# All four streams' chunk scores go to VectorE and GpSimd through a ScalarE copy

## The chip, the cores and the metric

The kernel runs on all 8 cores of one Trainium2 chip, each core on its own eighth of the batch (8 images). The metric is the device time in microseconds of the slowest core. In the profile PE is TensorE (PEld its weight loads), DVE is VectorE, ACT is ScalarE, POOL is GpSimd and SP is SyncE.

## The reference

An image batch of 64 x 64 channels x 32 x 32 goes through a recurrence along diagonals, a bidirectional state-space block over 1,024 tokens, and a small mixture of experts, each added to its input:

```python
x = x + _L0_conv_ref(_gn(x), ...)                 # recurrence over 63 diagonals
t = _to_tokens(x)
t = t + _L1_attn_ref(_ln_t(t), ...)               # two _mamba3, the second on the reversed sequence
t = t + _L1_ffn_ref(_ln_t(t), ...)                # 8 experts, top 2
```

The state-space block works in chunks. What the change touches is its diagonal term, the middle two factors of

```python
Lmat = jnp.exp(_segsum(dAc.transpose(0, 1, 3, 2)))
Y_diag = jnp.einsum('bcln,bcsn,bchls,bcshp->bclhp', Cc, Bc, Lmat, xc)
states = jnp.einsum('bcln,bclh,bclhp->bchpn', Bc, decay_st, xc)
Y_off = jnp.einsum('bcln,bchpn,bclh->bclhp', Cc, prev, jnp.exp(Acs))
```

The scores (Cc times Bc) are one 128x128 matrix for a chunk of a stream, the decays Lmat are four such, one for each of four heads, and their product weighs xc.

## The kernel before

A core first runs the recurrence (up to about 125 us of the profile), then the token part for two images at a time, so four times. For a pair, `front` projects and prepares, and `chunks` runs the state-space block, while the experts of the pair before go beside the next `front`. The kernel takes chunks of 128 tokens (Q), so `chunks` has eight steps (NCH), and in each it handles four streams (NST): two directions times two images. A stream q has the scores in PSUM bank 4, columns 128q to 128q+127, and the exponents of its decays, four heads of 128, in PSUM bank q.

The order on every engine is written out by hand, and semaphores order the engines against one another; `await_(engine, signal, t, n)` waits until a signal has been raised n times for the pair t. For chunk k of a pair:

- PE: `within` (L759, weighted xc, four streams), `states` (L779), `carried` (L768, from the state), then for chunk k+2 `masks` (L724, bf16 matmuls that put minus infinity where needed), `scores` of the first two streams (L744, e=0), `decays` (L731), and `scores` of the other two (e=1). `within` of stream 0 to 2 waits for DVE's multiply, of stream 3 for POOL's. `scores` with e=0 waits until DVE's three multiplies of the chunk before (`m_done`) and ACT's copy (`gs_done`) have read the bank. `within` of the next chunk waits until DVE has added the skip and the state. In the first three pairs transposes and projections for the next pair (`turn_in`, `turn_normed`, L504; `raw_dt`) go in between.
- ACT: exponential of stream 0 (L1039) into `LMS`, then the copy of stream 3's scores out of bank 4 into `GS` (L1044, 128x128), then the exponentials of streams 1 to 3. `GS` and `LMS` have two buffers. At some steps a square, a copy or a spread for the next pair or a square of the gated y follows.
- DVE: for chunk k+1 three multiplies (L1381, streams 0 to 2, four heads at once, the scores broadcast over the heads and read in PSUM), then for chunk k two skip sums (L1399, waiting for `carried`), the state's decay (L1407) and the state's sum (L1409). In the first three pairs it then does a piece of the next pair's layer norm (L1161 to L1186). The multiplies wait for the copy `gs_done` and for their exponentials `exp_done`.
- POOL, which has no access to PSUM: for chunk k+1 the decayed x of both directions (L1495, two operations), the multiply of stream 3 from `GS` (L1503), then for chunk k two gate multiplies (L1520, waiting for the skip sums).

Of the kernel before, what the change touches and what calls it, by code (L numbers as in the profile page):

```python
# [8 lines left out]
ALU = mybir.AluOpType  # L9
ACT = mybir.ActivationFunctionType  # L10
AX_X = mybir.AxisListType.X

P = 128
# [14 lines left out]
HEADS, HD, NS = 4, 32, 32  # L28
# [3 lines left out]
Q = P  # L32
# [4 lines left out]
NST = 4  # L37
# [59 lines left out]
def await_(eng, signal, t, n):  # L97

    i, ahead = t
    eng.wait_ge(signal.sem, i * signal.per + (ahead * signal.per + n))  # L100
# [16 lines left out]
def build(nc, d, out):  # L117
    with ExitStack() as ctx:
# [3 lines left out]
        def sem(name):  # L122
            return ctx.enter_context(nc.semaphore(name))
# [28 lines left out]
        ps = ctx.enter_context(nc.psum_tensor("ps", [P, 8, HALF], F32))  # L152
        top = [0]

        def carve(n):
            top[0] += n
            assert top[0] <= WORK, top[0]
            return work[:, top[0] - n:top[0]]
# [60 lines left out]
        ST = carve(NST * HD).rearrange("p (q m) -> p q m", q=NST)  # L219

        ELAST = carve(NST * NCH).rearrange("p (q k) -> p q k", q=NST)
        GS = [carve(Q) for _ in range(2)]
        LNS = carve(4 * 16).rearrange("p (s n) -> p s n", s=4)
        LG = [carve(16 * NE).rearrange("p (n e) -> p n e", e=NE) for _ in range(5)]
        LGS = carve(4 * 16).rearrange("p (s n) -> p s n", s=4)
# [28 lines left out]
        def signal(name, per):  # L254
            return Signal(sem(name), per)
# [17 lines left out]
        ce_done = [signal(f"ce_{n}_done", 2) for n in ("fwd", "bwd")]  # L273
        seg_mm, g_half, g_mm = signal("seg_mm", NST * NCH), signal("g_half", NCH), signal("g_mm", NCH)
        exp_done = signal("exp_done", NST * NCH)

        m_done, mp_done, gs_done = signal("m_done", (NST - 1) * NCH), signal("mp_done", NCH), signal("gs_done", NCH)
        ya_mm, y_mm = signal("ya_mm", NST * NCH), signal("y_mm", 2 * (NCH - 1))
# [160 lines left out]
        def _(pe):  # L439
# [294 lines left out]
            def scores(t, k, e):  # L734

                c, p0 = chunk(2 * e, k), 64 * e
                if e:
                    await_(pe, g_half, t, k + 1)
                elif k:
                    await_(pe, m_done, t, (NST - 1) * k)  # L740
                    await_(pe, gs_done, t, k)
                for b in range(2):
                    q = 2 * e + b
                    ins = mm(ps[:, 4, Q * q:Q * q + Q], BCS[p0:p0 + 32, b, Q * c:Q * c + Q],  # L744
                             C4[p0:p0 + 32, q, Q * c:Q * c + Q], start=True, stop=True, tile_position=(p0, 0))
                ins.then_inc((g_mm if e else g_half).sem, 1)
# [87 lines left out]
        def _(act):  # L834
            do = nc.scalar.activation
# [194 lines left out]
            def chunks(t, before, behind):  # L1030
                for k in range(NCH + 1):
                    for q in range(NST):
                        if k < NCH:
                            await_(act, seg_mm, t, NST * k + q + 1)
                            if k >= 2:
                                await_(act, ya_mm, t, NST * (k - 2) + q + 1)
                            elif k == 0 and before is not None:
                                await_(act, scaled, before, NUNIT)
                            do(LMS[k % 2][:, q, :, :], ps[:, q, :].rearrange("p (h t) -> p h t", h=HEADS), ACT.Exp, bias=0.0).then_inc(exp_done.sem, 1)  # L1039
                            if q == 0:  # L1040
                                await_(act, g_mm, t, k + 1)
                                if k >= 2:
                                    await_(act, mp_done, t, k - 1)
                                do(GS[k % 2], ps[:, 4, Q * (NST - 1):Q * NST], ACT.Copy).then_inc(gs_done.sem, 1)  # L1044
                        quarter = 4 * (k - 1) + q
                        for f in SQUARES.get(quarter, ()):
                            f(t)
                        if behind is not None:
                            for f in BEHIND.get(quarter, ()):
                                f(behind, t)  # L1050
# [4 lines left out]
        def _(dve):  # L1055
            tt, ts, stt = nc.vector.tensor_tensor, nc.vector.tensor_scalar, nc.vector.scalar_tensor_tensor
# [313 lines left out]
            def chunks(t, before, behind):  # L1370
                def times_scores(k, q):

                    LM = LMS[k % 2]
                    if q == NST - 1:
                        return
                    if q == 0:

                        await_(dve, gs_done, t, k + 1)
                        await_(dve, g_mm, t, k + 1)
                    await_(dve, exp_done, t, NST * k + q + 1)  # L1380
                    tt(LM[:, q, :, :], LM[:, q, :, :], ps[:, 4, Q * q:Q * q + Q].unsqueeze(1).to_broadcast([P, HEADS, Q]),  # L1381
                       ALU.mult).then_inc(m_done.sem, 1)

                for q in range(NST):
                    times_scores(0, q)
                for k in range(NCH):
                    for q in range(NST):
                        if k + 1 < NCH:
                            times_scores(k + 1, q)
                        if q < NST - 1:  # L1390
                            begin(behind, 4 * k + q)
                    for e in range(2):
                        c = chunk(2 * e, k)
                        qs, cs = slice(2 * e, 2 * e + 2), slice(Q * c, Q * c + Q)
                        if k:
                            await_(dve, y_mm, t, 2 * (k - 1) + e + 1)
                        else:
                            await_(dve, st_mm, t, e + 1)
                        stt(XC[:, qs, cs], XC[:, qs, cs], col(C_D + e), ps[:, 6 + e, 0:2 * Q].rearrange("p (b t) -> p b t", b=2),  # L1399
                            ALU.mult, ALU.add).then_inc(y_skip.sem, 1)  # L1400
                    new = ps[:, 6:8, 2 * Q:2 * Q + 2 * HD].rearrange("p e (b m) -> p e b m", b=2)
                    state = ST.rearrange("p (e b) m -> p e b m", e=2)
                    if k == 0:
                        nc.vector.memset(ST, 0.0).then_inc(st_done.sem, 1)
                    else:
                        await_(dve, st_done, t, 2 * k)
                        tt(ST, ST, ELAST[:, :, k:k + 1].to_broadcast([P, NST, HD]), ALU.mult).then_inc(st_done.sem, 1)  # L1407
                    await_(dve, st_done, t, 2 * k + 1)
                    tt(state, state, new, ALU.add).then_inc(st_done.sem, 1)  # L1409
                    begin(behind, 4 * k + NST - 1)  # L1410
# [4 lines left out]
        def _(pool):  # L1415
            tt = nc.gpsimd.tensor_tensor
# [68 lines left out]
            def chunks(t, before, behind):  # L1485
                await_(pool, xdt_done, t, 8)
                await_(pool, zt_done, t, 2)

                def decayed_x(k):
                    if k >= 2:  # L1490
                        await_(pool, st_mm, t, 2 * (k - 1))
                    for e in range(2):
                        c = chunk(2 * e, k)
                        hv = lambda a: a.rearrange("p q (h c) -> p q h c", h=HEADS)
                        tt(hv(XDEC[:, k % 2, 2 * e:2 * e + 2, :]), hv(XDT[:, 2 * e:2 * e + 2, c, :]),  # L1495
                           ZT[:, c, 2 * e:2 * e + 2, HEADS:2 * HEADS].unsqueeze(3).to_broadcast([P, 2, HEADS, HD]), ALU.mult).then_inc(xdec_done.sem, 1)

                def times_scores(k):

                    LM = LMS[k % 2][:, NST - 1, :, :]  # L1500
                    await_(pool, exp_done, t, NST * (k + 1))
                    await_(pool, gs_done, t, k + 1)
                    tt(LM, LM, GS[k % 2].unsqueeze(1).to_broadcast([P, HEADS, Q]), ALU.mult).then_inc(mp_done.sem, 1)  # L1503

                decayed_x(0)
                times_scores(0)
                for k in range(NCH):
                    if k + 1 < NCH:
                        decayed_x(k + 1)
                        times_scores(k + 1)  # L1510
                    if k == 0:
                        if before is not None:
                            await_(pool, moe_mm, before, NUNIT // 2)
                        cp(HOLD, RES).then_inc(hold_done.sem, 1)

                    for e in range(2):
                        c = chunk(2 * e, k)
                        qs, cs = slice(2 * e, 2 * e + 2), slice(Q * c, Q * c + Q)
                        await_(pool, y_skip, t, 2 * k + e + 1)
                        tt(SZ[:, qs, cs], SZ[:, qs, cs], XC[:, qs, cs], ALU.mult).then_inc(yg_done.sem, 1)  # L1520
# [126 lines left out]
```

## Time and profile before

| | before |
|---|---|
| median of 3 runs | 662.98 us (660.26 to 665.42) |
| profiled execution | 659.17 us; span of its slowest core 657.3 us (cores 653.4 to 657.3) |
| granted TensorE clock, mean of a core | 0.873 to 0.889 |
| busy: PE, DVE, ACT, POOL | 525.1, 429.2, 329.8, 255.0 us |
| the four chunk phases, from the span's start | 190 to 241, 312 to 362, 433.5 to 481, 555 to 594 us |

All times in the profile are of one execution on its slowest core, counted from its first instruction. Busy is the time in which an engine has an instruction under way; idle time before an instruction carries the name of what ended it. The granted clock is a share of full speed.

### The profile page before, as it was taken

How to read it: one execution, taken by the hardware profiler on the slowest of the kernel's cores; microseconds unless marked ns; L12 is line 12 of the kernel's file. 1: busy time of each engine (PE TensorE's matmuls, PEld its weight loads, DVE VectorE, ACT ScalarE, POOL GpSimd, SP SyncE). 2: the span in 40 equal slices, each digit the busy share in tenths (PEclk: the TensorE clock that was granted, in tenths of full speed). 3: DMA queues.
4: the chain of work that ended last, by engine and by line, in shares of the span. 5: the costliest groups of instructions: out<-in, count | busy, mean ns of one | idle time of the engine just before them, and what ended most of it. 6: DMA issues, size and time to landing. Idle time of an engine off the chain costs nothing.

```text
span 657.3 us, 18951 instructions; the slowest of 8 cores (653.4 to 657.3 us)
## 1 busy us (share of the span) xinstructions
PE 525.1 (80%) x8040; PEld 325.6 (50%) x8040; DVE 429.2 (65%) x862; ACT 329.8 (50%) x730; POOL 255.0 (39%) x351
## 2 busy tenths in 40 slices
PE   0069999819969889989887998988899888997356
PEld 0057776713348653354666345457743363773232
DVE  0758788437365956677797586777747687683354
ACT  0065555445654579470456948135687552464100
POOL 0124565200656740612686042247620621791100
PEclk9999999658896889889798997988799789698559
DMA  9200001112200000520110052010004121000021
GB/s 230 93 2 5 4 4 52 53 32 59 69 0 19 20 2 9 120 65 0 34 35 3 1 128 66 1 33 3 2 2 93 36 65 30 4 5 1 15 50 32
DMA packets 10093, 24.34 MB, mean 37 GB/s; under 512 B 2428, under 2 KB 5656, under 8 KB 8984
## 3 DMA queue, kind: packets, MB, share of 16 engines
q1 hardware_dynamic: 8472, 21.58, 13.3%
q10 hardware_dynamic: 1536, 1.55, 1.0%
q8 instruction: 63, 1.03, 0.6%
q14 instruction: 22, 0.18, 0.1%
HBM read 6.87 MB, written 3.67 MB: 16 GB/s over the span
## 4 chain that ended last, share of the span: by engine, by line
PE 57%; DVE 20%; ACT 13%; issue 5%; ACTq 2%; POOL 2%; DMA 1%; POOLq 0%; DVEq 0%
PE ps L455 9%; PE ps L559 8%; PE ps L759 4%; PE ps L744 4%; PE ps L662 4%; PE ps L581 4%; DVE sb_work L1381 4%; PE ps L504 3%; PE ps L646 3%; PE ps L554 3%; PE ps L768 3%; DVE sb_work L1167 2%; PE ps L570 2%; PE ps L562 2%; DVE sb_work L1255 2%
## 5 line engine op out<-in xcount | busy, mean ns | idle before, releaser
L1039 ACT ACTIVATE sb_work<-ps 128x512 f32<-128x512 f32 x128 | 71.5, 600 | 64.3 <-PE ps L731 64.1
L455 PE MATMUL ps<-sb_work 64*64 64x128 f32 (+31 forms) x2536 | 82.5, 268 | 3.5 <-DVE sb_work L1143 1.3
L1381 DVE TENSOR_TENSOR sb_work<-sb_work,ps 128x512 f32<-128x512 f32 x96 | 61.2, 681 | 32.9 <-ACT sb_work L1044 22.4
L1460 POOL TENSOR_TENSOR sb_work<-sb_work,sb_hdelta 128x512 bf16<-128x512 f32 x32 | 37.3, 1201 | 111.6 <-DVE sb_work L1222 111.6
L455 PEld LDWEIGHTS ps<-sb_work 64*64 64x64 f32 x2536 | 67.3, 143 | 13.9 <-DVE sb_work L1143 10.5
L1495 POOL TENSOR_TENSOR sb_work<-sb_work 128x256 f32<-128x256 f32 x64 | 48.6, 779 | 44.5 <-DVE sb_work L1255 44.5
L559 PE MATMUL ps<-sb_work,sb_wc 128*128 128x512 f32 x128 | 64.2, 657 | 0.0
L744 PE MATMUL ps<-sb_work 32*128 32x128 f32 x256 | 52.5, 332 | 7.1 <-DVE sb_work L1381 6.7
L1503 POOL TENSOR_TENSOR sb_work<-sb_work 128x512 f32<-128x512 f32 x32 | 40.9, 1277 | 38.3 <-ACT sb_work L1039 38.3
L1325 DVE TENSOR_TENSOR sb_work<-sb_work,ps 128x512 f32<-128x512 f32 x64 | 41.1, 683 | 19.5 <-PE ps L646 19.5
L1520 POOL TENSOR_TENSOR sb_work<-sb_work 128x256 f32<-128x256 f32 x64 | 46.6, 748 | 13.6 <-DVE sb_work L1399 13.5
L759 PE MATMUL ps<-sb_work 128*32 128x128 f32 x1024 | 43.9, 325 | 9.6 <-DVE sb_work L1399 7.9
L744 PEld LDWEIGHTS ps<-sb_work 32*128 32x128 f32 x256 | 39.4, 216 | 19.2 <-DVE sb_work L1381 8.4
L1442 POOL TENSOR_TENSOR sb_work<-sb_work 128x128 f32<-128x128 f32 (+30 forms) x62 | 24.6, 396 | 62.3 <-ACT sb_work L866 36.9
L504 PE MATMUL ps<-sb_ident,sb_work 128*128 128x128 f32 x128 | 26.2, 356 | 23.0 <-DVE sb_work L1186 19.2
L559 PEld LDWEIGHTS ps<-sb_work,sb_wc 128*128 128x128 f32 x128 | 25.6, 206 | 35.2 <-issue 34.5
L913 ACT ACTIVATE sb_work<-ps,sb_cols 128x512 f32<-128x512 f32 x48 | 31.5, 685 | 22.1 <-PE ps L559 20.8
L1149 DVE TENSOR_TENSOR ps<-ps,sb_work 64x128 f32<-64x128 f32 (+30 forms) x124 | 33.4, 269 | 13.8 <-ACT sb_work L866 9.4
L759 PEld LDWEIGHTS ps<-sb_work 128*32 128x32 f32 x1024 | 32.6, 129 | 16.8 <-DVE sb_work L1399 9.1
L1474 POOL TENSOR_TENSOR sb_work<-sb_work 128x1024 f32<-128x1024 f32 x8 | 18.7, 2358 | 53.6 <-DVE sb_work L1251 53.6
L974 ACT ACTIVATE sb_work<-ps 128x512 f32<-128x512 f32 x8 | 4.8, 598 | 68.5 <-PE ps L662 68.5
L1399 DVE SCALAR_TENSOR_TENSOR sb_work<-sb_work,sb_cols,ps 128x256 f32<-128x256 f32 x64 | 28.5, 476 | 13.7 <-PE ps L768 13.7
(178 smaller groups left out, 1085.3 us busy)
## 6 DMA issues: line engine op xcount, KB each, us to landing
sb_work<-sb_work SPq DMA_DIRECT2D x48, 256.0 KB, 4.6
out<-sb_work SPq DMA_DIRECT2D x8, 256.0 KB, 3.2
sb_work<-t_scratch SPq DMA_DIRECT2D x3, 512.0 KB, 3.6
sb_work<-in_x SPq DMA_DIRECT2D x4, 256.0 KB, 7.6
sb_work<-in_x ACTq DMA_DIRECT2D x4, 256.0 KB, 6.6
t_scratch<-sb_work SPq DMA_DIRECT2D x1, 768.0 KB, 5.2
sb_reset<-in_reset SPq DMA_DIRECT2D x1, 512.0 KB, 6.9
sb_work<-in_share_of SPq DMA_DIRECT2D x1, 512.0 KB, 7.2
```

The source lines that it names most:

```text
L455: ins = mm(to(h), w[rows, m], rhs[rows], start=start, stop=stop, skip_group_check=True, tile_position=(C * h, C * (h ^ GATE_AT[g][2])))
L504: t = nc.tensor.transpose(dst[:, Q * (k % KH):Q * (k % KH + 1)], src[:, Q * k:Q * k + Q], ident[:])
L559: ins = mm(o, wc[:, e, jj, 0:DI], xs[:, a:a + HALF], start=jj == 0, stop=jj == 1)
L744: ins = mm(ps[:, 4, Q * q:Q * q + Q], BCS[p0:p0 + 32, b, Q * c:Q * c + Q], C4[p0:p0 + 32, q, Q * c:Q * c + Q], start=True, stop=True, tile ...
L759: ins = mm(ps[hs, bank, ys], XDT[:, q, c, hs], LMS[k % 2][:, q, h, :], start=q % 2 == 0, stop=k == 0, skip_group_check=True, tile_position ...
L1039: do(LMS[k % 2][:, q, :, :], ps[:, q, :].rearrange("p (h t) -> p h t", h=HEADS), ACT.Exp, bias=0.0).then_inc(exp_done.sem, 1)
L1325: tt(XW[i % NST], XD[:, b, HALF * u:HALF * u + HALF], ps[:, 4 + i % 2, :], ALU.mult).then_inc(scaled.sem, 1)
L1381: tt(LM[:, q, :, :], LM[:, q, :, :], ps[:, 4, Q * q:Q * q + Q].unsqueeze(1).to_broadcast([P, HEADS, Q]), ALU.mult).then_inc(m_done.sem, 1)
L1460: tt(V[:, k, :, :], W2[:, Q * k:Q * k + Q].unsqueeze(1).to_broadcast([P, HEADS, Q]), hdelta[:].unsqueeze(2).to_broadcast([P, HEADS, Q]), A ...
L1495: tt(hv(XDEC[:, k % 2, 2 * e:2 * e + 2, :]), hv(XDT[:, 2 * e:2 * e + 2, c, :]), ZT[:, c, 2 * e:2 * e + 2, HEADS:2 * HEADS].unsqueeze(3).to ...
L1503: tt(LM, LM, GS[k % 2].unsqueeze(1).to_broadcast([P, HEADS, Q]), ALU.mult).then_inc(mp_done.sem, 1)
L1520: tt(SZ[:, qs, cs], SZ[:, qs, cs], XC[:, qs, cs], ALU.mult).then_inc(yg_done.sem, 1)
```

## The change

ACT's copy takes all four streams' scores of a chunk (128x512 in place of 128x128), so `GS` has two buffers of that size. DVE's three multiplies read their scores from `GS` in SBUF, not from PSUM; POOL's multiply reads the last quarter of the same buffer. Accordingly PE's `scores` no longer wait for DVE's multiplies of the chunk before, only for the copy; DVE's first multiply waits for the copy alone; and the copy waits, from chunk 2 on, until DVE's three multiplies of two chunks before have read the buffer, as it already did for POOL's.

```diff
-        GS = [carve(Q) for _ in range(2)]
+        GS = [carve(NST * Q) for _ in range(2)]
...
                 elif k:
-                    await_(pe, m_done, t, (NST - 1) * k)
                     await_(pe, gs_done, t, k)
...
                                 await_(act, g_mm, t, k + 1)
                                 if k >= 2:
                                     await_(act, mp_done, t, k - 1)
-                                do(GS[k % 2], ps[:, 4, Q * (NST - 1):Q * NST], ACT.Copy).then_inc(gs_done.sem, 1)
+                                    await_(act, m_done, t, (NST - 1) * (k - 1))
+                                do(GS[k % 2], ps[:, 4, :], ACT.Copy).then_inc(gs_done.sem, 1)
...
                     if q == 0:
-
                         await_(dve, gs_done, t, k + 1)
-                        await_(dve, g_mm, t, k + 1)
                     await_(dve, exp_done, t, NST * k + q + 1)
-                    tt(LM[:, q, :, :], LM[:, q, :, :], ps[:, 4, Q * q:Q * q + Q].unsqueeze(1).to_broadcast([P, HEADS, Q]),
+                    tt(LM[:, q, :, :], LM[:, q, :, :], GS[k % 2][:, Q * q:Q * q + Q].unsqueeze(1).to_broadcast([P, HEADS, Q]),
                        ALU.mult).then_inc(m_done.sem, 1)
...
-                    tt(LM, LM, GS[k % 2].unsqueeze(1).to_broadcast([P, HEADS, Q]), ALU.mult).then_inc(mp_done.sem, 1)
+                    tt(LM, LM, GS[k % 2][:, Q * (NST - 1):].unsqueeze(1).to_broadcast([P, HEADS, Q]), ALU.mult).then_inc(mp_done.sem, 1)
```

## Rows read from the trace of the kernel before

**Rows 1.** The page: busy us, share of the span and instructions of each engine.
```profile
PE 525.1 (80%) x8040; PEld 325.6 (50%) x8040; DVE 429.2 (65%) x862; ACT 329.8 (50%) x730; POOL 255.0 (39%) x351
```

**Rows 2.** Busy time by stretch, the chunk phases: start:end, length, busy us (instructions), clock, DMA.
```profile
190.00:241.00 51.00, 40.54 (x984) 32.73 (x987) 37.92 (x68) 27.92 (x55) 34.54 (x40) 0.83 0.05 13
312.00:362.30 50.30, 42.98 (x985) 34.41 (x988) 36.64 (x66) 28.01 (x56) 33.22 (x39) 0.80 0.09 23
433.50:481.10 47.60, 39.08 (x984) 31.15 (x986) 36.63 (x65) 28.50 (x56) 33.16 (x39) 0.86 0.05 14
555.00:594.00 39.00, 34.20 (x948) 28.51 (x952) 28.64 (x55) 21.02 (x43) 32.05 (x39) 0.87 0.07 17
```

**Rows 3.** Groups by line: shapes, count | busy us, mean ns | idle before, releasers.
```profile
L1381 DVE TENSOR_TENSOR sb_work<-sb_work,ps 128x512 f32<-128x512 f32 x96 | 61.3, 682 | 32.8 <-ACT sb_work L1044 22.3 <-ACT sb_work L1039 10.5
...
L744 PE MATMUL ps<-sb_work 32*128 32x128 f32 x256 | 52.1, 330 | 7.0 <-DVE sb_work L1381 6.6
...
L1044 ACT ACTIVATE sb_work<-ps 128x128 f32<-128x128 f32 x32 | 8.9, 278 | 5.0 <-PE ps L744 5.0
```

**Rows 4.** Timeline of POOL, last pair: start us, us, line, shapes, count.
```profile
577.86 1.27 POOL L1503 TENSOR_TENSOR sb_work<-sb_work 128x512 f32<-128x512 f32 x1
579.09 1.47 POOL L1520 TENSOR_TENSOR sb_work<-sb_work 128x256 f32<-128x256 f32 x2
580.51 1.19 POOL L1495 TENSOR_TENSOR sb_work<-sb_work 128x256 f32<-128x256 f32 x2
581.66 1.27 POOL L1503 TENSOR_TENSOR sb_work<-sb_work 128x512 f32<-128x512 f32 x1
```

**Rows 5.** Timeline of PE, last pair: `within`, five steps apart.
```profile
572.13 1.08 PE L759 MATMUL ps<-sb_work 128*32 128x128 f32 x32
...
592.18 1.08 PE L759 MATMUL ps<-sb_work 128*32 128x128 f32 x32 [1.44 <-DVE sb_work L1399]
```

**Rows 6.** Timeline of PE, second pair: `within`, masks, scores.
```profile
331.43 1.08 PE L759 MATMUL ps<-sb_work 128*32 128x128 f32 x32
...
349.88 0.28 PE L724 MATMUL ps<-sb_mask,sb_ident_bf 32*32 32x128 bf16 x16 [0.46 <-ACT sb_work L1039]
351.38 0.48 PE L744 MATMUL ps<-sb_work 32*128 32x128 f32 x2 [1.22 <-DVE sb_work L1381]
...
354.33 1.94 PE L759 MATMUL ps<-sb_work 128*32 128x128 f32 x32
...
359.92 1.08 PE L759 MATMUL ps<-sb_work 128*32 128x128 f32 x32 [0.54 <-issue]
```

**Rows 7.** One line's instructions: count, ns min/median/max, first to last start us, shapes.
```profile
L974 ACT ACTIVATE sb_work<-ps x8: 597/598/600, 305.5 to 652.5; 128x512 f32<-128x512 f32 x8
...
L1267 DVE TENSOR_TENSOR sb_work<-sb_work x8: 680/682/686, 261.0 to 607.3; 128x512 f32<-128x512 f32 x8
...
L1407 DVE TENSOR_TENSOR sb_work<-sb_work x28: 286/579/925, 209.6 to 595.0; 128x128 f32<-128x128 f32 x28
```

**Rows 8.** Timeline of DVE, second pair: the state's sum.
```profile
352.70 0.29 DVE L1409 TENSOR_TENSOR sb_work<-sb_work,ps 128x128 f32<-128x128 f32 x1
```

**Rows 9.** Timeline of DVE, first pair, at the start of its chunk phase.
```profile
192.11 2.77 DVE L1235 TENSOR_TENSOR sb_work<-sb_work 128x1024 f32<-128x1024 f32 x2
```

**Rows 10.** Timeline of POOL, the same stretch.
```profile
192.27 3.08 POOL L1495 TENSOR_TENSOR sb_work<-sb_work 128x256 f32<-128x256 f32 x2 [1.27 <-DVE sb_work L1255]
```

**Rows 11.** Timeline of DVE, last pair: three multiplies.
```profile
580.32 1.88 DVE L1381 TENSOR_TENSOR sb_work<-sb_work,ps 128x512 f32<-128x512 f32 x3 [0.72 <-ACT sb_work L1044]
```

**Rows 12.** Busy time by stretch, as rows 2: last and second pair.
```profile
574.00:594.00 20.00, 17.80 (x600) 15.03 (x595) 16.18 (x33) 11.17 (x22) 17.93 (x23) 1.00 0.02 5
...
349.00:362.00 13.00, 10.78 (x241) 8.63 (x236) 7.55 (x16) 8.13 (x16) 6.58 (x8) 0.74 0.01 3
```

## The prediction, written before the changed kernel ran

> **What bounds the kernel now.** I read the busy rows of the page first: no engine is full over the whole span (PE 80%, DVE 65%, POOL 39%) [rows 1], so the sum has to be made by stage. The change touches only the four chunk phases, one for each pair of images, and the second view cuts these out [rows 2]: 51.0, 50.3, 47.6 and 39.0 us, 187.9 us of the 657.3 us span. What the reader is to see there: POOL is busy 32 to 35 us in a phase whatever its length, so it has 14 to 17 us to spare in the first three and only 7 us in the last; DVE and PE are busy three quarters or more.
>
> The third view groups the phases' instructions by line [rows 3]. A step's POOL work is two decayed-x multiplies, one score multiply and two gate multiplies. Its DVE work is three score multiplies (682 ns), two skip sums, the state's decay and sum, and in the first three pairs some layer-norm pieces. PE idled 6.6 us in all before score matmuls because those multiplies were late; this wait the change takes from PE.
>
> The fourth view is time order. In the last pair POOL runs without a gap: its score multiply starts at 577.86 and again at 581.66, so its five operations take **3.80 us a step** [rows 4]. PE's matmuls "within the chunk" start at 572.13 and, five steps later, at 592.18: 4.01 us a step [rows 5]. PE and POOL are within 0.2 us of each other there. In the second pair the same five steps last from 331.43 to 359.92, 5.70 us each [rows 6].
>
> **The change, part by part.** The copy on ACT goes from 128x128 to 128x512: 278 ns [rows 3] becomes 598 ns, by a copy of this form elsewhere [rows 7]. That is 0.32 us in each of 32 steps, 10.2 us of ACT's time. Behind it on ACT stand three exponentials of its step, and DVE's first multiply already waited for the copy, so the 0.32 us lies ahead of both. A step longer than the chain through ACT covers it; where that cover is gone it costs 0.32 us a step, at most 10.2 us. I take zero beside the larger term below, which sets the pace.
>
> The copy's new wait, for DVE's three multiplies two chunks back, costs nothing: the copy follows the scores on PE, and PE issues these after matmuls that have waited for the same multiplies. DVE's dropped wait for the scores changes nothing, as the copy comes after them. POOL reads another slice of the same buffer: nothing.
>
> PE's scores now wait for the previous copy only, which is done long before. The clearest case is a late step of the second pair: PE has finished its masks by 350.16, idles 1.22 us, starts at 351.38, and its next matmuls within the chunk run at 354.33 [rows 6]. Those also wait for the state's sum on DVE, which ends at 352.99 [rows 8], so some 1.3 us a pair can be had in the first three pairs at best. For the last I count nothing, as POOL sets its pace after the change.
>
> Now the multiplies. Both inputs of DVE's come from SBUF after the change. Alone that changes nothing: 682 ns for this shape from SBUF [rows 7] and 682 ns now [rows 3]. The Trainium skill ("VectorE: DVE Perf Modes", section on the TRN2 errata) gives a VectorE operation 58 fixed cycles from SBUF against 120 from PSUM; by that 96 multiplies would save 62 cycles each at 0.96 GHz, an estimate of 6 us of DVE's time, and the sum would be 669 us at the least instead of 675. The rows say otherwise, and I go by them.
>
> **But the operand moves to the memory that POOL reads too.** In [rows 9, 10] two DVE operations with two SBUF inputs of 1,024 elements meet POOL's decayed-x pair: POOL needs 3.08 us for what takes 1.19 us at 580.51 [rows 4]. Each DVE operation kept POOL off for (3.08 - 1.19)/2 = 0.95 us. The state's decay, also with two SBUF inputs, takes 286 ns undisturbed and up to 925 [rows 7], so DVE waits for POOL as well; the three multiplies with an operand in PSUM keep to 1.88 us beside a POOL that never pauses [rows 4, 11]. The Trainium skill ("SBUF — State Buffer", "SBUF: two separate sides") says that a VectorE operation with two SBUF inputs and a GpSimd one hold a shared port pair by turns, each for its whole instruction. On that rule each multiply would cost POOL its whole 0.68 us, and the last pair would be 1 us worse than the upper end below.
>
> No row has a 512-element DVE operation with two SBUF inputs against POOL. Bounds: nothing, if it always falls into POOL's gaps; 0.60 us, its own pitch (three take 1.88 us at 0.68 each). By elements 0.95/2 = 0.47 us, which I take, as it comes from the nearest row. Three a step add 1.41 us to POOL's 3.80: **5.21 us a step**, 5.60 at the upper end.
>
> Last pair: five steps of 5.21 are 26.05 us against 20.05 us: +6.0 us (upper +8.0; lower +3, if half of the multiplies find POOL idle, which it is for 2.1 us of 20 [rows 12]). The start of that phase, 17 us up to 572.13 for the lead-in and two steps, is slow enough to hide it. First three pairs: 5.21 us fits into 5.70 us, so the port does not set the pace, but each multiply may wait for the POOL operation under way, and the skip sums, the state's sum and PE's next step stand behind the third on DVE. All 15 multiplies of five steps at 0.47 us would be 7 us; if all fall beside other waits it is nothing, less the 1.3 us that PE gets back. DVE idles 32.8 us before its multiplies already, waiting for ACT [rows 3], and much is absorbed there, so I stay near the low end: +2 us a pair. **Sum: 6.0 + 3 x 2 = +12 us.** The profiled execution took 659.17 us (span 657.3), 3.8 us under the median of 662.98; against the median the sum gives 675 us. Late next are POOL's gate multiplies, and behind them ACT's squares at the phase's end.
>
> **Rivals.** About 1% (6.6 us) is what a measurement of this kernel can tell from no change.
>
> (a) *The forecast:* POOL and DVE take turns and the last pair's pace becomes POOL's: +7 to +26 us. The upper end is 8 us in the last pair and 6 us in each other. Chance 0.55. For it: [rows 7, 9, 10]. Against: the room in the first three pairs.
>
> (b) *The turns fall into the slack.* Multiplies meet POOL's gaps in three pairs, and PE gets its 1.3 us: from 3 x (-1.3) + 3 to 0 + 6, that is -1 to +6 us, 662 to 669 us. For it: POOL's 14 to 17 us of idle time there [rows 2]. Chance 0.31.
>
> (c) *PE is freed and no turn is taken:* the second input is read with a stride of zero, four heads from one slice, and DVE might fetch it without holding POOL off. Then PE's 6.6 us [rows 3] come back, and its clock may stay up: in the step after the stall 32 matmuls took 1.94 us, against 1.08 in the last pair [rows 5, 6], with a granted clock of 0.74 there and 1.00 here [rows 12], that is, partly at 1.2 GHz and all at 2.4. It decides if a multiply stays under 0.70 us beside POOL. Price: -6.6, and up to 0.86 a pair more: 654 to 656 us. Against: the state's decay also reads a broadcast and waits for POOL all the same. Chance 0.09, of which 0.05 beyond 1%.
>
> (d) *PE falls to its lower level*, as it would idle over 1 us a step in the last pair. 0.86 us more for these 32 matmuls, and as much for the 32 of equal width that carry the state, make 1.7 us a step: 5.7 instead of 4.01 in the last pair, 0.5 us above the port's pace, and 8.6 us in each other pair if its five steps all fall, half of that at least: +27 to +40 us with the 12. Chance 0.05.
>
> That the change does not do what it says is open only for the wait on PE: it is gone by the code, but others take its place (the exponentials, then the state's sum), and (a) counts it so.
>
> **How the numbers follow.** The likeliest case gives 675 us; alone it spans 670 to 689. The range adds (b), down to 662 less the spread of 1 us in it: 661 to 689 us, and leaves out (c), (d) and a little of the edges. Faster by over 1%: 0.05, from (c). Within 1%: (b), the rest of (c), and 0.01 from the edge of (a): 0.36. Slower: the rest of (a) and (d), 0.59.
>
> **What would show it.** Right: DVE's multiply at a mean over 0.85 us with single ones over 1.2, POOL's decayed-x over 0.85 us, POOL's steps in the last pair at 5.0 to 5.6 us without gaps, that phase some 6 us longer and the first three 1 to 3 us, PE's wait before scores for the multiplies gone, ACT's copy at 0.60 us. Wrong: multiplies at 0.68 us throughout, which is (c); slower multiplies in phases of the old length, which is (b); a granted clock well under 1.00 in the last pair's second half, which is (d). Any stage outside the chunk phases that moves by over 1 us would be a step that I have missed.

## The result, and the profile after

The change makes the kernel slower: the median goes from 663.25 us (660.26 to 665.42, 4 runs) to 678.58 us (678.26 to 702.28, 4 runs), a ratio of **1.0233, interval 1.0182 to 1.0283**, or +15.3 us. One of the four runs of the changed kernel, 702.28 us, had one die at a lower clock, and the ratio leaves it out. The profiled execution took 678.39 us against 659.17, +19.2 us.

The page's busy row after, against [rows 1]:

```profile
PE 532.8 (79%) x8028; PEld 336.2 (50%) x8040; DVE 460.2 (68%) x862; ACT 339.5 (50%) x730; POOL 278.6 (41%) x351
```

DVE has 31.0 us more to do and POOL 23.6 us more, though neither got a single instruction more. ACT's 9.7 us are the wider copy. The groups by line of the slowest core (columns as in [rows 3]) say whose time it is:

```profile
L1380 DVE TENSOR_TENSOR sb_work<-sb_work 128x512 f32<-128x512 f32 x96 | 89.1, 978 | 17.8 <-ACT sb_work L1045 14.8 <-ACT sb_work L1039 2.8
...
L1494 POOL TENSOR_TENSOR sb_work<-sb_work 128x256 f32<-128x256 f32 x64 | 63.3, 1008 | 47.4 <-DVE sb_work L1256 47.4
L744 PE MATMUL ps<-sb_work 32*128 32x128 f32 x256 | 54.3, 339 | 3.2 <-issue 2.9
L1519 POOL TENSOR_TENSOR sb_work<-sb_work 128x256 f32<-128x256 f32 x64 | 52.1, 832 | 24.7 <-DVE sb_work L1398 24.5
L759 PE MATMUL ps<-sb_work 128*32 128x128 f32 x1024 | 47.6, 344 | 23.8 <-DVE sb_work L1398 15.9 <-issue 7.9
L1502 POOL TENSOR_TENSOR sb_work<-sb_work 128x512 f32<-128x512 f32 x32 | 43.9, 1372 | 21.9 <-ACT sb_work L1039 21.9
```

The same groups before (POOL's three and PE's matmuls within the chunk; DVE's and the scores' are in [rows 3]):

```profile
L1495 POOL TENSOR_TENSOR sb_work<-sb_work 128x256 f32<-128x256 f32 x64 | 48.5, 778 | 44.9 <-DVE sb_work L1255 44.9
L1520 POOL TENSOR_TENSOR sb_work<-sb_work 128x256 f32<-128x256 f32 x64 | 46.6, 747 | 13.6 <-DVE sb_work L1399 13.5
L759 PE MATMUL ps<-sb_work 128*32 128x128 f32 x1024 | 44.3, 327 | 10.0 <-DVE sb_work L1399 8.2 <-issue 1.8
...
L1503 POOL TENSOR_TENSOR sb_work<-sb_work 128x512 f32<-128x512 f32 x32 | 40.8, 1276 | 38.5 <-ACT sb_work L1039 38.5
```

A multiply of DVE takes 978 ns on the mean, not 682 [rows 3]: 28 us of its 31. A decayed-x of POOL takes 1,008 ns where it took 778, a gate multiply 832 (747), a score multiply 1,372 (1,276). PE no longer waits for the multiplies before its scores, as the change says; but it now waits 15.9 us before the matmuls within the chunk, where it waited 8.2, for DVE's skip sums that stand behind the late multiplies. The spread of one line's instructions (ns, min/median/max) shows that the long multiplies are long by a wait, not by their own work:

```profile
L1380 DVE TENSOR_TENSOR sb_work<-sb_work x96: 677/1034/1752, 199.0 to 609.2; 128x512 f32<-128x512 f32 x96
...
L1494 POOL TENSOR_TENSOR sb_work<-sb_work x64: 607/1058/1595, 195.9 to 607.0; 128x256 f32<-128x256 f32 x64
...
L1045 ACT ACTIVATE sb_work<-ps x32: 592/597/598, 198.4 to 607.4; 128x512 f32<-128x512 f32 x32
```

An undisturbed multiply still takes 677 ns. The time order of the last pair on core 5 shows the turns, first POOL, then DVE, to be read against [rows 4, 11]:

```profile
591.31 1.26 POOL L1502 TENSOR_TENSOR sb_work<-sb_work 128x512 f32<-128x512 f32 x1
592.53 1.93 POOL L1519 TENSOR_TENSOR sb_work<-sb_work 128x256 f32<-128x256 f32 x2
594.43 2.08 POOL L1494 TENSOR_TENSOR sb_work<-sb_work 128x256 f32<-128x256 f32 x2
596.47 1.26 POOL L1502 TENSOR_TENSOR sb_work<-sb_work 128x512 f32<-128x512 f32 x1
```

```profile
591.58 1.14 DVE L1406 TENSOR_TENSOR sb_work<-sb_work 128x128 f32<-128x128 f32 x1
592.75 0.29 DVE L1408 TENSOR_TENSOR sb_work<-sb_work,ps 128x128 f32<-128x128 f32 x1
593.18 2.85 DVE L1380 TENSOR_TENSOR sb_work<-sb_work 128x512 f32<-128x512 f32 x3
```

POOL has no gap in this step, which takes 596.47 - 591.31 = **5.16 us** where it took 3.80. The decayed-x pair takes 2.08 us where it took 1.19, because two of DVE's three multiplies fall into it: (2.08 - 1.19)/2 = 0.45 us each. The three multiplies take 2.85 us where they took 1.88. PE's matmuls within the chunk on that core, as in [rows 5], are five steps and 25.89 us apart, where 20.05 us were:

```profile
582.85 1.08 PE L759 MATMUL ps<-sb_work 128*32 128x128 f32 x32 [0.50 <-issue]
```

```profile
608.74 1.08 PE L759 MATMUL ps<-sb_work 128*32 128x128 f32 x32 [1.22 <-DVE sb_work L1398]
```

For the whole kernel I read on each core the start of the matmuls within the chunk, from the first to the eighth step of each pair, and took the mean of the eight cores. These **phase times** are the main measure of what follows, as they leave out most of what the change does not touch. The ratio in the last column is that of the whole time, to the kernel before measured beside it:

| us, mean of 8 cores | pair 1 | 2 | 3 | 4 | sum | ratio to before |
|---|---|---|---|---|---|---|
| before | 38.3 | 38.7 | 37.3 | 30.2 | 144.6 | |
| changed | 41.5 | 41.9 | 41.7 | 37.8 | 162.9 | 1.0233 |
| copy only | 39.2 | 40.2 | 38.8 | 30.7 | 148.8 | 1.0061 |
| changed, wait restored | 42.9 | 43.2 | 43.1 | 39.0 | 168.2 | 1.0488 |
| exponentials in PSUM | 39.6 | 41.3 | 41.0 | 32.8 | 154.7 | 1.0165 |
| the same, scores first | 40.8 | 39.6 | 40.5 | 32.1 | 153.0 | 1.0103 |
| light POOL, before | 35.6 | 36.2 | 35.3 | 28.2 | 135.2 | 0.9808 |
| light POOL, changed | 35.1 | 37.2 | 36.1 | 31.0 | 139.5 | 0.9948 |
| one chunk | 37.7 | 38.1 | 39.1 | 30.8 | 145.5 | 1.0079 |
| changed, with PE fillers | 41.5 | 41.9 | 41.6 | 36.8 | 161.8 | 1.0194 |
| changed, again | 42.0 | 41.8 | 41.8 | 38.4 | 164.0 | 1.0209 |
| the same with PE fillers | 41.6 | 41.5 | 41.6 | 36.5 | 161.3 | |

The phases grew by 18.3 us (3.2, 3.2, 4.4 and 7.6), the whole span by 18.1 us on the mean of the cores.

The last two rows are of one chip, which is not that of the row above them. Each row is of one execution, and a phase's length goes with the granted clock. Here is the second pair's phase of the kernel before on core 0 and on core 5, columns as in [rows 2]: 36.76 us at a clock of 0.90, 39.82 at 0.77.

```profile
323.34:360.10 36.76, 30.52 (x825) 25.01 (x825) 30.77 (x57) 22.39 (x46) 27.16 (x33) 0.90 0.06 17
```

```profile
320.10:359.92 39.82, 35.21 (x826) 28.94 (x826) 30.48 (x57) 22.19 (x45) 26.88 (x33) 0.77 0.06 16
```

So a difference of a microsecond or two in a sum decides nothing by itself.

### The profile page after: what moved, and what is told of

Its sections match the earlier page's. It is cut to its first block, busy times and chain, and to the rows that moved or that the text cites. A ratio compares the mean times of both kernels' runs of the same rounds, so it can differ in the third digit from the quotient of the medians.

```text
span 676.6 us, 18911 instructions; the slowest of 8 cores (672.1 to 676.6 us)
## 1 busy us (share of the span) xinstructions
PE 532.8 (79%) x8028; PEld 336.2 (50%) x8040; DVE 460.2 (68%) x862; ACT 339.5 (50%) x730; POOL 278.6 (41%) x351
## 4 chain that ended last, share of the span: by engine, by line
PE 53%; DVE 24%; ACT 12%; issue 5%; POOL 2%; ACTq 2%; DMA 1%; POOLq 0%; DVEq 0%
PE ps L456 8%; PE ps L560 8%; DVE sb_work L1380 6%; PE ps L759 4%; PE ps L744 4%; PE ps L582 4%; PE ps L663 4%; PE ps L768 3%; PE ps L555 3%; PE ps L647 2%; PE ps L505 2%; PE ps L571 2%; DVE sb_work L1168 2%; DVE sb_work L1398 2%; DVE sb_work L1256 2%
## 5 line engine op out<-in xcount | busy, mean ns | idle before, releaser
L1380 DVE TENSOR_TENSOR sb_work<-sb_work 128x512 f32<-128x512 f32 x96 | 89.1, 978 | 17.8 <-ACT sb_work L1045 14.8
L1459 POOL TENSOR_TENSOR sb_work<-sb_work,sb_hdelta 128x512 bf16<-128x512 f32 x32 | 37.3, 1200 | 111.6 <-DVE sb_work L1223 111.6
L1494 POOL TENSOR_TENSOR sb_work<-sb_work 128x256 f32<-128x256 f32 x64 | 63.3, 1008 | 47.4 <-DVE sb_work L1256 47.4
L759 PE MATMUL ps<-sb_work 128*32 128x128 f32 x1024 | 47.6, 344 | 23.8 <-DVE sb_work L1398 15.9
L1519 POOL TENSOR_TENSOR sb_work<-sb_work 128x256 f32<-128x256 f32 x64 | 52.1, 832 | 24.7 <-DVE sb_work L1398 24.5
L744 PE MATMUL ps<-sb_work 32*128 32x128 f32 x256 | 54.3, 339 | 3.2 <-issue 2.9
L1326 DVE TENSOR_TENSOR sb_work<-sb_work,ps 128x512 f32<-128x512 f32 x64 | 41.1, 684 | 20.2 <-PE ps L647 16.7
L1502 POOL TENSOR_TENSOR sb_work<-sb_work 128x512 f32<-128x512 f32 x32 | 43.9, 1372 | 21.9 <-ACT sb_work L1039 21.9
L759 PEld LDWEIGHTS ps<-sb_work 128*32 128x32 f32 x1024 | 36.0, 136 | 30.9 <-DVE sb_work L1398 19.6
L744 PEld LDWEIGHTS ps<-sb_work 32*128 32x128 f32 x256 | 40.9, 223 | 15.7 <-PE ps L744 8.4
L505 PE MATMUL ps<-sb_ident,sb_work 128*128 128x128 f32 x128 | 25.9, 353 | 25.4 <-DVE sb_work L1187 21.7
L560 PEld LDWEIGHTS ps<-sb_work,sb_wc 128*128 128x128 f32 x128 | 25.7, 207 | 35.6 <-issue 34.9
L768 PE MATMUL ps<-sb_work 32*32 32x128 f32 x896 | 40.4, 334 | 0.0
```

Of the source, the lines that this page charges most:

```text
L505: t = nc.tensor.transpose(dst[:, Q * (k % KH):Q * (k % KH + 1)], src[:, Q * k:Q * k + Q], ident[:])
L560: ins = mm(o, wc[:, e, jj, 0:DI], xs[:, a:a + HALF], start=jj == 0, stop=jj == 1)
L759: ins = mm(ps[hs, bank, ys], XDT[:, q, c, hs], LMS[k % 2][:, q, h, :], start=q % 2 == 0, stop=k == 0, skip_group_check=True, tile_position ...
L768: ins = mm(ps[hs, bank, ys], ST[hs, q, :], ED[hs, q, Q * c:Q * c + Q], start=False, stop=True, skip_group_check=True, tile_position=(32 * ...
L1326: tt(XW[i % NST], XD[:, b, HALF * u:HALF * u + HALF], ps[:, 4 + i % 2, :], ALU.mult).then_inc(scaled.sem, 1)
L1380: tt(LM[:, q, :, :], LM[:, q, :, :], GS[k % 2][:, Q * q:Q * q + Q].unsqueeze(1).to_broadcast([P, HEADS, Q]), ALU.mult).then_inc(m_done.sem, 1)
```

## The experiments

**The copy alone.** The first experiment keeps DVE on PSUM and PE's wait, and widens only the copy.

```diff
-do(GS[k % 2], ps[:, 4, Q * (NST - 1):Q * NST], ACT.Copy)
+do(GS[k % 2], ps[:, 4, :], ACT.Copy)
```

> The kernel before with one part of the change: ACT copies all four streams' scores (128x512), POOL reads its quarter of the copy, but DVE's multiplies still read PSUM and PE still waits for them. Theory T (DVE and POOL take turns for the memory, and that is the loss): multiplies stay at 0.68 us, POOL's decayed-x at 0.61; the copy costs at most 0.32 us in the 18 places where DVE waited for it, 5.8 us, so 0 to +6 us, ratio 0.998 to 1.010, and the last pair keeps steps near 4.1 us. Rival R (the longer copy ahead of multiplies and exponentials is the loss): +8 to +15 us, ratio 1.012 to 1.023.

Measured: ratio 1.0061 (1.0040 to 1.0083), +4.0 us; phases +4.3 us. The group rows:

```profile
L1381 DVE TENSOR_TENSOR sb_work<-sb_work,ps 128x512 f32<-128x512 f32 x96 | 61.2, 682 | 37.6 <-ACT sb_work L1044 28.2 <-ACT sb_work L1039 9.4
```

The multiplies keep to 682 ns, and DVE waits 28.2 us for the copy where it waited 22.3 [rows 3]. Alone the copy costs something, about a quarter of the loss; rival R falls. The prediction had taken it at nothing.

**PE's wait restored.** The changed kernel with the one removed wait put back.

```diff
                 elif k:
+                    await_(pe, m_done, t, (NST - 1) * k)
                     await_(pe, gs_done, t, k)
```

> The changed kernel with PE's wait for DVE's multiplies before the next scores put back. T: multiplies still near 0.95 us; PE now also waits for them, so the time is that of the changed kernel or up to 10 us more, 1.023 to 1.038 of before, with 5 to 20 us of PE idle time before the scores. Rival Q (the early scores themselves hurt, by a changed order on PE and ACT): most of the loss comes back, ratio 1.00 to 1.01.

Measured: ratio **1.0488 (1.0442 to 1.0534)**, +32 us, above the 10 us that T had allowed over the changed kernel. Rival Q falls: the early scores help, and by much. The rows:

```profile
L1381 DVE TENSOR_TENSOR sb_work<-sb_work 128x512 f32<-128x512 f32 x96 | 87.1, 957 | 32.2 <-ACT sb_work L1046 26.9 <-ACT sb_work L1040 5.2
...
L745 PE MATMUL ps<-sb_work 32*128 32x128 f32 x256 | 56.0, 349 | 18.7 <-DVE sb_work L1381 18.0
```

With multiplies at 957 ns PE idles 18.0 us before its scores, not 6.6 [rows 3]. With the copy alone this splits the change into three parts, in this order. By the ratios, each to the kernel before measured beside it: the copy +4 us, the operand in SBUF with all waits kept +28 us (1.0488 over 1.0061 is 1.042), the released PE -17 us (1.0233 over 1.0488 is 0.976). By the phase times: +4.3, +19.4 and -5.3 us, the last as 1.3, 1.3, 1.4 and 1.2 us in the four pairs. Much of what the ratios add to the last part lies between the phases: the three stretches there took 251.0 us in sum with the wait and 244.5 without (mean of the cores). In each of them PE waits 1.7 us for multiplies, where it waited some 0.5 before, ahead of the next pair's first matmuls within the chunk. At the same clock the first stretch took 83.19 us with the wait (core 0) and 81.63 without (core 1 of the changed kernel):

```profile
243.41:326.60 83.19, 72.39 (x483) 35.34 (x486) 58.09 (x84) 45.95 (x72) 25.26 (x21) 0.93 0.20 45
```

```profile
243.89:325.52 81.63, 74.30 (x487) 35.49 (x487) 57.47 (x84) 47.25 (x74) 24.93 (x21) 0.93 0.21 46
```

And the slowest core with the wait spent 87.5 us at a clock of 0.87 in two of the three stretches, so some of the 17 us is the clock's.

**One SBUF input in place of two.** Here DVE still reads the scores from SBUF, but the exponentials of streams 0 to 2 from PSUM.

```diff
-do(LMS[k % 2][:, q, :, :], ps[:, q, :]..., ACT.Exp)
+do(LMS[k % 2][:, q, :, :] if q == NST - 1 else ps[:, q, :]..., ps[:, q, :]..., ACT.Exp)
...
-tt(LM[:, q, :, :], LM[:, q, :, :], GS[k % 2][:, Q * q:Q * q + Q]..., ALU.mult)
+tt(LM[:, q, :, :], ps[:, q, :]..., GS[k % 2][:, Q * q:Q * q + Q]..., ALU.mult)
```

> The changed kernel, but for streams 0 to 2 ACT leaves the exponential in its PSUM bank, and DVE multiplies it from there with the scores of the copy in SBUF: one SBUF input in place of two. PE's masks of a stream then wait for that stream's multiply. T: multiplies back at 0.68 us, decayed-x at 0.61, POOL's last-pair step at 3.8, time within 6 us of before, ratio 0.995 to 1.010. Rival S (reading a broadcast operand from SBUF is slow in itself, whatever the other input): multiplies stay at 0.9 us or more, ratio 1.015 to 1.03.

The code cut leaves out the two waits that come with it: PE's masks of a stream wait for that stream's multiply, and the multiply waits for the matmuls that last read its buffer.

Measured: ratio 1.0165 (1.0115 to 1.0215), outside what T had said of the time and within what S had; but the multiplies are as T had said:

```profile
L1384 DVE TENSOR_TENSOR sb_work<-ps,sb_work 128x512 f32<-128x512 f32 x96 | 61.4, 683 | 41.9 <-ACT sb_work L1047 32.7 <-ACT ps L1041 9.3
...
L1498 POOL TENSOR_TENSOR sb_work<-sb_work 128x256 f32<-128x256 f32 x64 | 48.5, 778 | 45.9 <-DVE sb_work L1258 45.9
```

The scores come from the same copy by the same broadcast, and the multiplies are back at 683 ns and decayed-x at the 778 ns that the kernel before had (T's 0.61 us is what most take; the mean includes a few long ones in both kernels). Rival S falls: it takes the second SBUF input to make the multiplies slow, and the broadcast alone does not. That it also takes POOL is shown by the light kernels below. The phases are 10.1 us longer than before, 5.9 us more than with the copy alone.

**The same, with the scores ahead.** A guess at those 5.9 us: PE's masks now wait for the multiplies, and the scores stood behind them.

```diff
-                        masks(t, k + 2)
-                        scores(t, k + 2, 0)
-                        decays(k + 2)
-                        scores(t, k + 2, 1)
+                        scores(t, k + 2, 0)
+                        scores(t, k + 2, 1)
+                        masks(t, k + 2)
+                        decays(k + 2)
```

and on ACT the copy ahead of the first exponential.

> As the kernel with the exponentials left in PSUM (one SBUF input for DVE's multiplies), but the wait that it put ahead of PE's masks no longer stands ahead of the scores: PE issues both scores of a chunk before its masks, ACT copies them before the first exponential, and each stream's mask waits for its own multiply alone. Theory M (what that kernel lost beyond the copy, some 6 us, was masks and scores both waiting for the multiplies): 4 to 12 us less than it, ratio to before 0.997 to 1.010, chunk phases within 5 us of those of the copy alone. Rival (the loss is DVE's read of PSUM banks that ACT and PE use, or anything else that comes with exponentials in PSUM): it stays at 1.012 to 1.022.

Measured, on another chip: ratio 1.0103 (0.9999 to 1.0206), phases 153.0 us against 154.7. The ratios are some 4 us apart, the least that M had said, but their intervals overlap; the phases moved by 1.7 us, with the first pair at a lower clock than with the scores behind (0.76 against 0.82, mean of the cores). So M is neither shown nor excluded. What the exponentials in PSUM cost beyond the copy stays **open**; the multiplies' own speed is not it.

**POOL's work taken away.** Two kernels, before and changed, with one column of POOL's gate multiplies and decayed-x; the other columns are left out, so neither computes the reference.

```diff
-tt(SZ[:, qs, cs], SZ[:, qs, cs], XC[:, qs, cs], ALU.mult)
+tt(SZ[:, qs, Q * c:Q * c + 1], SZ[:, qs, Q * c:Q * c + 1], XC[:, qs, Q * c:Q * c + 1], ALU.mult)
...
+n = HD if t == (0, 0) and k < 2 else 1
-hv = lambda a: a.rearrange("p q (h c) -> p q h c", h=HEADS)
+hv = lambda a: a.rearrange("p q (h c) -> p q h c", h=HEADS)[:, :, :, 0:n]
```

> The kernel before with most of POOL's work in the chunk steps left out: gate multiplies do one column of 128, and decayed-x (from the first pair's third chunk on) one of 32 columns a head; POOL's score multiply stays. Only to be compared with its twin, the changed kernel with the same left out. Expected with either theory: 10 to 25 us under the kernel before where POOL had set the pace, or near it where DVE and PE do: 640 to 662 us.

> The changed kernel with the same POOL work left out. Theory T (turns with POOL are the loss): multiplies fall from 0.98 to 0.80 us or less, and the kernel takes between 8 us less and 5 us more than its twin, as PE's wait is gone and the copy costs some 4 us. Rival D (the loss does not come from POOL's operations, but from DVE's and ACT's own chain: SBUF operands and a longer copy): still 10 us or more above its twin, with multiplies over 0.9 us.

Measured: 645.96 us (ratio 0.9808, 0.9764 to 0.9851) and 654.75 us (0.9948, 0.9927 to 0.9969). The light twin of the changed kernel:

```profile
L1380 DVE TENSOR_TENSOR sb_work<-sb_work 128x512 f32<-128x512 f32 x96 | 61.7, 687 | 32.8 <-ACT sb_work L1045 24.0 <-ACT sb_work L1039 8.6
...
L1503 POOL TENSOR_TENSOR sb_work<-sb_work 128x512 f32<-128x512 f32 x32 | 44.7, 1396 | 79.8 <-ACT sb_work L1039 79.8
```

Of POOL's work only the score multiply is left at full size. The same multiplies with two SBUF inputs take 687 ns once POOL has little to do: it takes POOL's operations to make them slow, and rival D's 0.9 us falls. The phases differ by 4.2 us between the twins, where the full kernels differ by 18.3: about what the copy costs. The totals differ by 8.8 us, more than T had allowed; much of the rest lies between the chunk phases, where the twins' code differs only in the first chunks of a pair (the three stretches sum to 244.9 and 248.3 us on the mean of the cores). There it goes with the granted clock: in the first stretch of the changed twin six cores took 84.9 to 85.3 us at 0.88, the other two 81.0 at 0.95. Why the clock differs is open.

**PE kept busy in the last pair.** Four matmuls into an unused bank behind each step's scores.

```diff
+                    if behind is None and k < NCH - 1:
+                        for _ in range(4):
+                            mm(ps[:, 5, :], ident_bf[:], U[:, 0:HALF], start=True, stop=True, skip_group_check=True)
```

> The changed kernel, and in the last pair PE runs four matmuls of 512 bf16 columns into an unused bank after the scores of each step, where it idles over 1 us. Theory K (part of the last pair's loss beyond 6 us is PE at its lower clock level after idling): steps of 6.2 to 6.7 us on some cores go to 5.1 to 5.5 on all, the clock in that stretch goes up, and the kernel gains 1 to 4 us on the changed one, ratio to before 1.017 to 1.022. Rival: PE's clock follows something else, steps stay, and the fillers cost up to 4 us.

> The changed kernel again, as the twin of the next one on the same chip: ratio 1.018 to 1.028.

> The changed kernel with PE's filler matmuls in the last pair, again. K (PE's lower clock level is part of the last pair's loss): 1.5 to 4 us under its twin, steps of over 6 us only at the start of the last pair. Rival: within 1 us of its twin or above.

Measured: 1.0194 (1.0155 to 1.0233) the first time, without a twin on that chip; the second time, on another chip, 682.73 and 685.32 us against 685.49 to 686.34 us of the twin, which is 1.0209 (1.0136 to 1.0282) of the kernel before there. Two us in so few runs are too little to tell the two apart, as stages with the same code differ by more (last section). The traces can: the last phase is 36.5 us with fillers and 38.4 without (mean of the cores); it was 36.8 in the first run with fillers. Busy us by stretch in the middle of the last pair on core 2, columns as in [rows 2], without fillers and then with them:

```profile
591.80:609.80 18.00, 15.53 (x377) 13.09 (x379) 13.39 (x21) 8.05 (x17) 14.53 (x16) 0.72 0.01 4
```

```profile
577.00:597.70 20.70, 19.21 (x515) 14.24 (x517) 20.40 (x29) 11.39 (x22) 20.70 (x21) 1.00 0.02 4
```

Without fillers the granted clock was 0.72, so PE was at its 1.2 GHz level for part of the stretch; with them it was 1.00, and POOL went from 81% busy to no gap at all. With fillers the steps of that stretch are 5.1 to 5.2 us on this core, without them up to 6.7. So PE's lower level is some 1.9 us of the last pair's loss on that chip.

**One chunk alone.** The change in one step of three pairs, where PE had idled 1.22 us [rows 6]. The code cut shows where the copy is whole and where PE's wait is dropped; DVE reads `GS` in that step and PSUM in the others.

```diff
+whole_copy = k == 6 and t[0] < NB - 1
...
-                    await_(pe, m_done, t, (NST - 1) * k)
+                    if not (k == 7 and t[0] < NB - 1):
+                        await_(pe, m_done, t, (NST - 1) * k)
```

> The kernel before with the change made in one chunk step alone: in the first three pairs the scores of the seventh chunk are copied whole, DVE multiplies that chunk from SBUF, and PE's next scores do not wait for it. It is the step where PE idled 1.22 us. T: PE's wait is gone there, three multiplies meet POOL's score multiply and one or two take over 1 us; net between 1.3 us a pair gained and 0.7 lost, 4 us less to 2 us more, ratio 0.994 to 1.003. Rival (early scores are worth little anywhere): 1 to 4 us more, 1.002 to 1.006.

Measured: ratio 1.0079 (1.0055 to 1.0103), +5.2 us, outside T's range and beyond the rival's. The nine multiplies concerned:

```profile
L1384 DVE TENSOR_TENSOR sb_work<-sb_work 128x512 f32<-128x512 f32 x9 | 8.9, 1041 | 0.0
```

PE's wait for multiplies before scores shrank from 6.6 to 2.0 us, and the multiplies took 1.04 us. The phases grew by only 1.0 us, so most of the 5 us is not placed. The first two pairs even took 0.7 us less each, about half of the 1.3 us that T had allowed, while the third took 1.8 us more, at a clock of 0.81 where it had been 0.87, and the unchanged last one 0.5 us more. So whether the change in that step or the clock loses the time is open; the kernel as a whole did not gain. No kernel that I ran and that does all the work beats the one before.

## Why the prediction was right, and where not

The forecast was slower, 675 us, +12 against the median, in a range of 661 to 689; it came to 678.58, +15.3. The direction and the cause of it hold; that the sum comes so near is in part luck, as the terms below show.

- **Mechanism (a), right.** Turns between DVE's two-input multiplies and POOL: multiplies at 0.978 us (over 0.85 said), singles to 1.752 (over 1.2 said), decayed-x at 1.008 (over 0.85 said). One SBUF input, or a light POOL, brings the multiplies back to 0.68.
- **The price of a turn, right.** 0.47 us of POOL a multiply was scaled from [rows 9, 10]; 0.45 was found. POOL's step was put at 5.21 us; 5.16. Five steps of the last pair were put at 26.05 us; 25.89 on core 5. The rule of the Trainium skill ("SBUF — State Buffer", "SBUF: two separate sides") of a pair of ports held in turns agrees with this trace in that both engines' operations get longer where they meet; its whole instruction, 0.68 us of POOL, is more than the 0.45 us that a multiply took from POOL here, and the measurement decides.
- **The last pair's sum, short.** +6.0 said, +7.6 found, and +6.3 with the fillers in the second run. So the turns were sized about right, and case (d), which had a chance of 0.05, holds on some cores as well: PE idles in the longer steps and its clock falls. Over the same five steps cores 0, 5 and 6 took 25.9 to 26.0 us, the other five 26.8 to 30.3. In the last 18 us of that phase core 2 had a clock of 0.50, PE at its 1.2 GHz level and busy throughout; earlier in the phase it had idled:

```profile
578.00:594.00 16.00, 12.26 (x352) 10.37 (x345) 14.70 (x22) 9.06 (x18) 16.00 (x16) 0.85 0.01 4
594.00:612.00 18.00, 17.47 (x344) 14.44 (x343) 11.18 (x20) 7.20 (x12) 13.10 (x16) 0.50 0.02 4
```

- **The first three pairs, short.** +2 us each said, +3.2, 3.2 and 4.4 found. The copy, which the sum had at nothing, alone lengthened them by 0.9, 1.4 and 1.5; what is left, 2.3, 1.8 and 2.9, is near the 2 said. That "5.21 us fits into 5.70 us" did not keep the multiplies from meeting POOL: on core 5 the middle steps of the second pair took 5.6, 5.6, 6.4 and 7.2 us, against 5.1, 5.2, 5.3 and 7.3 before. In the step of 6.4 us the three multiplies took 3.72 us, and PE waited 1.30 us for the skip sums behind them:

```profile
349.28 3.72 DVE L1380 TENSOR_TENSOR sb_work<-sb_work 128x512 f32<-128x512 f32 x3
```

```profile
354.77 1.93 PE L759 MATMUL ps<-sb_work 128*32 128x128 f32 x32 [1.30 <-DVE sb_work L1398]
```

  The clock is in these sums too: on the mean of the cores it was 0.85, 0.83 and 0.87 in these phases before and 0.80, 0.79 and 0.79 after. At 0.77 in both, the second pair took 39.82 us before (core 5, shown above) and 41.92 after (core 3), which is the 2 us said:

```profile
325.22:367.14 41.92, 35.38 (x825) 29.65 (x825) 36.54 (x57) 24.55 (x46) 33.65 (x36) 0.77 0.05 15
```

- **The copy at zero, not borne out.** Alone it costs 4.0 us (0.32 a step had given 10.2 at most). The step that failed is that a longer step covers it: DVE's wait for the copy was already open, 22.3 us, and grew by 5.9. What it costs beside the turns is open: in the changed kernel DVE waits only 14.8 us for it, and no run takes the wide copy alone out of that kernel.
- **PE's released wait at 1.3 us a pair, too small.** In the phases the changed kernel gets back 1.3, 1.3 and 1.4 us in the first three pairs, as said, but also 1.2 in the last, which was counted as nothing, and most of 6.5 us in the stretches between the phases, which had no term in the sum; by the ratios it is 17 us. I priced it by PE's idle time before the change, 6.6 us in all; with the longer multiplies that wait is 18.0 us. The turns with all waits kept were too small as well: 19.4 us in the phases and 28 by the ratios, not some 16. A gain and a loss that were both too small nearly cancelled, and that is the luck in the sum.
- **SBUF against PSUM as a source, right.** No gain: the undisturbed multiply took 677 ns against 673 to 690 before, and 687 on the mean with a light POOL. The 65 ns that I estimate from the figures of the Trainium skill ("VectorE: DVE Perf Modes", section on the TRN2 errata) are not seen.
- **Outside the chunk phases** no stage was to move by over 1 us. On the mean of the cores the stretches between phases went from 246.4 to 244.5 us in sum, and the lead-in from 200.8 to 202.4. Their code is the same but for the first chunks of a pair, which they contain, and single cores of one run differ by more. The 1.6 us of the lead-in are not explained.

## What to carry to other kernels

Before an operand of DVE is moved from PSUM to SBUF, look at what POOL does at that time: with a second SBUF input the two engines hold each other up, and where POOL has no gap, its step grows with each such operation, here by 0.45 us. Read the price of such a meeting from any place in the trace where it already happens, here two operations in the first pair's phase, and scale it; that gave the step to 1%. And price a wait that is taken away with the durations after the change, not those before, and in every stage that has it: put it back alone in an experiment, since a released wait can hide a good part of a loss.

## What the runs showed of the hardware

Two things about PE's clock. Stages whose code is the same in two kernels take a different time with it: the stretch from the first pair's last step to the second pair's first took 82.5 us at a granted clock of 0.93 in the kernel with fillers and 88.0 us at 0.82 in its twin on the same chip (core 2 of each), with 486 to 490 matmuls on record; busy us by stretch, as above:

```profile
247.60:335.60 88.00, 81.86 (x486) 38.13 (x486) 57.64 (x84) 46.85 (x73) 22.73 (x19) 0.82 0.19 43
```

```profile
238.90:321.40 82.50, 72.92 (x490) 34.60 (x492) 58.09 (x84) 45.65 (x72) 25.00 (x21) 0.93 0.21 45
```

That is 5.5 us, a third of the effect studied, which is why the phases, and the durations of single instructions, had to decide here rather than the totals. What made the clock differ there is open. And with four matmuls without a use, put where PE would have idled, that core had a clock of 1.00 in the middle of the last pair where its twin had 0.72, and the phase was shorter, not longer (36.5 us against 38.6).
